# A selective-scan kernel in which TensorE fills the next phase's PSUM banks last in each step

**Profiler page.** One profiled execution on the slowest core, in us unless ns is written; L12 is line 12 of the kernel. 1 busy time (PEld: TensorE's weight loads), 2 busy tenths in 40 slices (PEclk: granted clock), 3 DMA queues, 4 the chain that ended last, 5 costly groups with the idle time before them and its releaser, 6 DMA issues.

```text
span 1521.5 us, 13571 instructions
## 1 busy us (share of the span) xinstructions
PE 1278.9 (84%) x4312; PEld 620.1 (41%) x4312; DVE 1063.0 (70%) x1390; ACT 800.0 (53%) x1465; POOL 831.8 (55%) x571
## 2 busy tenths in 40 slices
PE   3348887989888997989979898989979898989974
PEld 3113433435434443444434444444434344435433
DVE  5337776686786687776876787775876777776942
ACT  0245555546835566447746475447645476445601
POOL 1615783548644684647744684647744684545630
PEclk9558998999989899989989999989989999989995
DMA  5130100102020100202020110202020110202000
GB/s 177 23 103 1 65 19 27 57 3 82 1 92 0 56 29 14 78 0 83 2 91 1 42 43 14 78 1 83 1 86 7 42 42 15 78 1 83 1 8 8
DMA packets 27225, 62.26 MB, mean 41 GB/s; under 512 B 5650, under 2 KB 13907, under 8 KB 27027
## 3 DMA queue, kind: packets, MB, share of 16 engines
q1 hardware_dynamic: 25875, 59.82, 11.5%
q0 software_dynamic: 1280, 1.58, 0.8%
HBM read 58.64 MB, written 2.75 MB: 40 GB/s over the span
## 4 chain that ended last, share of the span: by engine, by line
PE 51%; DVE 21%; ACT 14%; issue 11%; POOL 1%; DMA 1%; SPq 0%; DVEq 0%; POOLq 0%; ACTq 0%
PE ps L656 22%; PE ps L632 13%; DVE slots L842 9%; DVE diagB L790 4%; PE ps L650 3%; PE ps L552 3%; ACT L462 2%; ACT slots L462 2%; PE ps L582 2%; PE ps L562 2%; PE ps L603 2%; DVE gl L807 1%; ACT L443 1%; PE ps L573 1%; DVE carry L833 1%
## 5 line engine op out<-in xcount | busy, mean ns | idle before, releaser
L341 POOL TENSOR_TENSOR slots<-slots,crep 128x1024 f32<-128x1024 f32 x288 | 643.3, 2235 | 549.3 <-DVE carry L833 528.0
L842 DVE TENSOR_TENSOR_SCAN slots<-slots,ps 128x1024 f32<-128x1024 f32 x288 | 658.0, 2286 | 214.6 <-ACT slots L462 202.4
L656 PE MATMUL ps<-slots,ident 128*128 128x384 f32 x1536 | 558.0, 506 | 1.1 <-POOL slots L341 1.1
L632 PE MATMUL ps<-diagB,dtuT 64*128 64x512 f32 x1152 | 369.8, 691 | 95.3 <-DVE slots L842 95.1
L462 ACT ACTIVATE slots<-dt,a_neg 128x378 f32<-128x378 f32 x768 | 410.1, 602 | 0.4
L656 PEld LDWEIGHTS ps<-slots,ident 128*128 128x128 f32 x1536 | 287.1, 194 | 295.0 <-issue 115.2
L632 PEld LDWEIGHTS ps<-diagB,dtuT 64*128 64x128 f32 x1152 | 105.8, 199 | 205.0 <-DVE slots L842 135.1
L833 DVE TENSOR_TENSOR carry<-a_first,slots 128x16 f32<-128x16 f32 x192 | 52.5, 273 | 98.2 <-PE ps L632 92.8
L422 ACT ACTIVATE dtuT<-ps 128x384 f32<-128x384 f32 x48 | 23.5, 490 | 163.2 <-PE ps L573 163.2
L552 PE MATMUL ps<-x1T,w_in 96*128 96x384 f32 x192 | 77.0, 525 | 7.9 <-ACT prods L393 4.4
L218 POOL TENSOR_TENSOR xc<-xc,prods 128x384 f32<-128x384 f32 x84 | 78.4, 955 | 0.0
(11 more groups left out here) (127 smaller groups left out, 1164.2 us busy)
## 6 DMA issues: line engine op xcount, KB each, us to landing
crep<-c_rows SPq DMA_DIRECT2D x96, 512.0 KB, 3.6
slots<-in_x_pad SPq DMA_DIRECT2D x2, 1024.0 KB, 6.9
crep<-in_patches SPq DMA_DIRECT2D x1, 2048.0 KB, 10.1
out<-h SPq DMA_DIRECT2D x16, 96.0 KB, 2.9
out<-h SPq DMA_DIRECT2D x16, 48.0 KB, 3.0
w_in<-in_w_in SPq DMA_DIRECT2D x1, 576.0 KB
w_fc<-in_w_fc SPq DMA_DIRECT2D x2, 288.0 KB
c_rows<-xdbl SPq DMA_DIRECT2D x32, 12.0 KB
```

The source lines that it names most:

```text
L341: g.tensor_tensor(h, h, crep[:, PARTS * hf + j, :], ALU.mult).then_inc(S["prodd"], 1)
L632: ins = mm(ps[:, Q % 2 * 2 + s, :], dtuT[rows, dr, p, c * 128:(c + 1) * 128], diagB[rows, dr, hf, p, :], start=True, stop=True, tile_posit ...
L656: ins = mm(bank, ident[:, :], v[:, :, n, :], start=False, stop=(hf == 1 and n == HS - 1))
L842: v.tensor_tensor_scan(h, h, ps[:, b:b + 2, :].rearrange("p a b -> p (a b)")[:, way], 0.0, ALU.mult, ALU.add).then_inc(S["scanned"], 1)
```

**Starting point.**

| | before |
|---|---|
| median of 3 runs | 1519.3 us (1518.92 to 1524.58) |
| profiled execution | 1524.03 us, span 1521.5 us |
| PE busy | 1278.9 us (84%) |
| DVE busy | 1063.0 us (70%) |
| POOL busy | 831.8 us (55%) |
| ACT busy | 800.0 us (53%) |
| mean granted clock of TensorE | 0.911 |
| chain that ended last | PE 51%, DVE 21%, ACT 14%, issue 11% |

**Computes.**

```python
def selective_scan(u, dt, A, Bm, C, Dskip):
    dA = jnp.exp(jnp.einsum('bld,dn->bldn', dt, A))
    dBu = jnp.einsum('bld,bln->bldn', dt * u, Bm)
    def step(h, xs):
        dA_t, dBu_t, C_t = xs
        h = dA_t * h + dBu_t
        y = jnp.einsum('bdn,bn->bd', h, C_t)
        return (h, y)
    ...
    return ys.transpose(1, 0, 2) + u * Dskip
# around it, in each direction:
xc = silu(causal_conv1d(xh, conv_w, conv_b)); x_dbl = xc @ x_proj_w.T
dt = softplus(x_dbl[..., :DT_RANK] @ dt_proj_w.T + dt_proj_b)
# behind both directions: out_proj, residual, layer norm, gelu MLP, residual,
# layer norm and the tree of 21 nodes, whose output is added
```

**Patch.** In TensorE's program the fill of the next phase moves from the front of each step to its end, behind the reduction, `pre` and `post` of that step. Nothing else differs; the instructions, their operands and what each waits for are the same.

```diff
             fill(0)
             for Q in range(BLOCKS * PHASES):
                 k, q = divmod(Q, PHASES)
-                if Q + 1 < BLOCKS * PHASES:
-                    fill(Q + 1)
                 if Q >= 4 and (Q - 4) % PARTS < 2:
                     reduce((Q - 4) // PARTS, (Q - 4) % PARTS)
                 i = PRE_PE.get(q)
...
                     pre(k, i)
                 if k and q in POST_PE:
                     post(k - 1, POST_PE[q])
+                if Q + 1 < BLOCKS * PHASES:
+                    fill(Q + 1)
```

**Predicted.** It took TensorE to bound most of a block and a chain through ScalarE and VectorE the rest. A 57 us gain less a 27 us loss nets 30 us, giving 1489 us, range 1450 to 1532 us.

**Outcome.** Run time went up by 2.0%.

| | before | after |
|---|---|---|
| median | 1521.94 us (4 runs, 1518.92 to 1525.96) | 1553.18 us (4 runs, 1548.94 to 1554.42) |
| span of the profiled execution | 1521.5 us | 1551.1 us |
| mean granted clock of TensorE | 0.911 | 0.91 |

The ratio is 1.0199, with a 95% interval of 1.0163 to 1.0234: the kernel became slower by 31 us. Busy times hardly moved. These are lines of the page after: busy time per engine, and the group of the fills (busy, mean ns of one | idle before them, releaser).

A forecast was written before the change was run, and what follows sets the result against it.

The forecast's parts named there:

- The loop of fill and scan: Between TensorE's fills and VectorE's scans: unaltered, as a phase's two banks still come free with the same scan; no size.
- The gain: VectorE's scans wait 202.4 us for decays, returning as 95.1 us of fills waiting for scans; 60% gone, 57 us.
- The loss: TensorE's 24 waits for diagonals, h and yz each grow by about a fill, 1.13 us, together 27 us.
- The named way to a slower kernel: Fill behind VectorE waits: 24 grow by a 2.88 us reduction (69 us), only 48 us of scan waits go; 1540 us.
- few waits for GpSimd: Reduction: TensorE has about 6 us of other work after a group's last fill; scan and product take 2.29 and 2.35.

**Why the prediction was wrong.**

**The main cause.** The kernel is 31 us slower for the place of the fill in one step of 36. In step 32 of a block TensorE waits twice for VectorE, 6.7 us for the diagonals of the next block and 2.3 us for an addition to h, which VectorE does behind the scan of phase 32. With the fill last, the order becomes scan 32, h, output matmul (1.00 us), fill (2.08 us), scan 33; before, scan 33 followed h at once. The interval between the two scans grew from 2.65 to 5.85 us in six blocks, and the time from scan 32 to the next block's first scan from 14.0 to 17.7 us, while the time up to scan 32 stayed (158.7 and 158.5 us). With the fill put first again in that step alone, and last in the 35 others, the kernel took 1525.9 us: 27 of the 31 us.

**What in that step costs.** Two things, which no run took apart fully. One is the fill's place behind the matmul that waits for h. The other is the clock: the reduction no longer stands behind a fill that waits for a scan, so it is done early, TensorE has nothing to do until the diagonals are built, and it comes back at half clock. In the last block, which has no such wait, the interval was 4.49 us and not 5.85, with the matmul at 0.59 us. From scan 32 to the next block the granted clock was 0.76 in block 4 of the change, 0.87 before and 1.00 with the fill first in step 32. Of the 3.56 us between the last and the change (13.67 and 17.23 us) about 1.1 are the fill and 2.4 the clock, an estimate from these lengths and from the 1.13 us of a fill. The kernel with the fill right behind the reduction in steps 5, 9 and 32 bears it out: scan 33 followed scan 32 by 2.65 us again, but with the wait for the diagonals (3.6 us) and a clock of 0.70 the stretch still took 17.1 us. The size also hangs on the other steps: with the fill last in steps 32 to 35 only, the kernel was 14 us slower, not 27.

**The loop of fill and scan was said to be unaltered.** This is the step that failed. The prediction reasoned that the two banks of a phase still come free with the same scan, and charged a wait of TensorE for VectorE with one fill of 1.13 us. It is true that the same scan frees the same banks, but the move closed a second loop through the part behind the scan. A wait of TensorE for VectorE was priced as TensorE's own lost time; behind it stood the one thing that VectorE would need, so VectorE stood still as well. VectorE's waits for fills rose from 97.9 to 330.3 us, which was in no term of the sum. Nor was the clock, which fell where TensorE now paused.

**The gain was priced at 57 us, from fills that would no longer wait for scans.** The mechanism was right and even stronger: that wait fell from 95.1 to 7.5 us, and the scans' wait for decays from 202.4 to 31.5 us. Moving the reduction is enough for it: with only the reduction moved ahead of the fill the kernel took 1489.4 us, 34 us less than before, with 80.6 us of waits for decays left. That this equals the forecast time is a coincidence of sizes, since that kernel lacks the moves that the forecast priced as a loss.

**The loss was priced at 27 us, 24 waits that grow by a fill each.** This term was too small and of the wrong kind. On top of the kernel with only the reduction ahead, the change costs 64 us. The projections, moved next, are 8 us of it and the part behind the scan, moved last, 56 us; the split holds for that order, as the part behind the scan ahead of the fill without the projections was not run. It isn't the length of the matmuls as such: in the trace before, those of the projections take about 23 us of a block and those of the part behind the scan about 16 (3.2 us of transposes on a line that both share are left out). Most of the 64 us lies ahead of step 32, where it cancels the gain: from scan 0 to scan 32 a block takes 150.6 us with only the reduction moved and 158.5 in the change, from scan 32 to the next block 16.6 and 17.7.

The total of TensorE's waits doesn't tell the cost: its wait for the diagonals did grow, from 18.6 to 62.2 us, but with the projections still ahead of the fill and the part behind the scan behind it that wait is 58.3 us and the kernel takes 1497.5 us. In step 5 an output projection waits 1.6 us for VectorE and the fill stands behind it, and in step 9 the projections wait for the diagonals. With the fill ahead of both, and behind the reduction in step 32, a block was 4.4 us shorter up to scan 32, and 3.5 us of that were lost behind it at the lower clock, so the kernel came to 1520.3 us, 6 less. In step 4 no wait is involved; twelve matmuls of 2.22 us ahead of the fill lengthen the interval between two scans by 2.34 us. How waits and lengths share the rest was not tried.

**The named way to a slower kernel (1540 us)** had the fill behind waits for VectorE, and that is a part of what happened, but it priced them as 24 equal waits that grow by a reduction. It stood at a chance of 22%, and the range ended at 1532 us. The measured 1553.2 us lies outside it.

**The reduction was said to gain few waits for GpSimd.** TensorE's waits for the product in the reduction (three lines) grew from 2.4 to 35.1 us. So the forecast of few was wrong too. These waits are no part of the 27 us of step 32, as the same two largest of them, 19.0 and 13.8 us, stand in the kernel with only step 32 put back, at 1525.9 us; what they cost in the other steps was not taken apart. The argument gave TensorE about 6 us of other work between a group's last fill and its reduction, and the rows it names show a reduction of 2.88 us and a fill of 1.13 us, 4.0 us together.

**Why it could be seen ahead.** TensorE ran its matmuls in program order in all these traces: the fill of phase 33 had its operands and its free banks, and started at 792.14 us, when the output matmul released by h had run. The Trainium skill, "TensorE: Matmul & The Clock Gate", section "Architectural detail: the array is 16× 32×32, not 1× 128×128", says that TensorE's queue can pull weight loads ahead of matmuls in flight. Here the load for the fill started at 792.13 us, 0.93 us behind the output matmul, so neither the fill nor its weights passed the matmul while it waited; that the fill could have run is shown by the kernel in which it stands ahead of that matmul and runs beside scan 32. And the profile before had the line on TensorE's wait for h (16.3 us in 7 waits, six of them in step 32), with the scan of phase 33 starting 0.45 us behind the start of that addition. Those two together are the loop. The wait of 6.7 us for the diagonals did not stand there: before, it was 0.3 to 0.7 us in step 32.

**What to carry to other kernels.**

When work moves in an in-order engine, list for every instruction that now stands ahead of the moved one which engine it waits for; if that is the engine which the moved instruction feeds, the two engines take turns and both lose the time. Price such a move in the intervals between steps of the fed engine, summed over a whole period, and not in the mover's total of waits: one interval may give back what its neighbour lost. Look too at what the move leaves an engine to do while it waits, since a longer pause can cost clock afterwards. And split a move that passes several kinds of work: here one part was worth 34 us of gain and the rest 64 us of loss.

**What the hardware showed.**

After 6.68 us in which TensorE waited, the fill of four matmuls took 2.08 us, where it takes 1.13 us at a granted clock of 1.00; the stretch from 788.41 to 805.64 us has a mean granted clock of 0.76, so part of it ran at the lower level of 1.2 GHz and not at 2.4. The Trainium skill, "TensorE: Matmul & The Clock Gate", section "HAM oscillation — how this bites in real kernels", ties such slow stretches to pauses in TensorE's work. This trace agrees: in the last block, where the wait for the diagonals is missing, two fills together took 1.99 us. The slow fill isn't the cause by itself: with the fill between the projections and the part behind the scan it takes the same 2.08 us, beside a scan of 2.29 us, and the next scan isn't late. What follows is slower at half clock all the same: 17.2 us from scan 32 to the next block there, at a granted clock of 0.70, against 13.7 at 1.00 with the fill first in step 32.
